# Recurrent block with a convolution: the last 64 of 320 features computed as pairs of taps, and as one product for both gates

## The diff under test

- The last 64 convolution outputs: instead of 10 products of 64 output rows and 512 columns, a half now takes 2 x 5 products of 128 output rows and 260 columns (`paired_taps`). Output rows 0 to 63 hold taps 0 and 1, rows 64 to 127 taps 2 and 3, whose sum is due 4 columns later. ScalarE copies the upper 64 rows, shifted by 4 columns, to the lower partitions (`upper`), and VectorE adds both and the bias (`add_halves`).
- The last 64 rows of the two gates are one product of 128 rows (`SHARED`), so a half has 5 gate groups of 3 products instead of 6. Their biases come from a row of ones in `conv`; ScalarE empties this bank with two activations of 64 rows.
- A gate group now contracts over the row group 2 first (`gate_group`), then 0 and 1; only the first group of a half waits for them.
- Order: in half 0 the paired taps come first, in half 1 between the two other row groups; `roots(0)` stands ahead of `upper(1)`, `add_halves(0)` behind the scans of piece 4, `add_halves(1)` behind the recurrence of half 0. The weights are laid out anew on the host, with the same number of bytes.

```diff
@@ -1846,8 +1846,8 @@
             def sb(n, shape, dt=F32):
                 return st.enter_context(nc.sbuf_tensor("R_" + n, shape, dt))
 
-            wconv = sb("wconv", [P, 10, R1])
-            wgate = sb("wgate", [P, 2, RC, R1])
+            wconv = sb("wconv", [P, 25, P])
+            wgate = sb("wgate", [P, 5, RC, P])
             w2 = sb("w2", [P, RC, C])
             hid = sb("hid", [P, CH, NB, TP])
             hid2 = sb("hid2", [P, NB, TP])
@@ -1858,12 +1858,16 @@
             lam = sb("lam", [P, 6, RC])
             ps = st.enter_context(nc.psum_tensor("R_ps", [P, 8, HALF], F32))
             zeros = sb("zeros", [P, 2 * C])
-            names = ("ld_conv ld_gate ld_w2 zeroed done evac lam_ln "
+            names = ("ld_conv ld_gate ld_w2 zeroed done evac upper_copied halves_added lam_ln "
                      "lam_ready a2_ready a_ready one_minus root_ready scan_ready").split()
             s = {n: sem("R_" + n) for n in names}
             clear_spent()
             block = st.enter_context(nc.Block())
-            G_CONV, G_GATE, G_OUT = (6, 15), (9, 18), 24
+            FIRST_ROWS, PAIRED, A_GATE, SHARED, X_GATE, G_OUT = (8, 15), (6, 16), (10, 19), (12, 21), (13, 22), 24
+            LAST_ROWS = (9, 18)
+            evac_order = [*range(6)] + [g for h in range(2) for g in (FIRST_ROWS[h], LAST_ROWS[h], A_GATE[h], A_GATE[h] + 1,
+                                                                      SHARED[h], X_GATE[h], X_GATE[h] + 1)]
+            evac_count = lambda g: evac_order.index(g) + 1
             h512 = lambda h: slice(h * HALF, (h + 1) * HALF)
 
             @block.sync
@@ -1881,7 +1885,7 @@
                 pstep.mark(pool.memset(zeros[:, :], 0.0))
                 pool.memset(hid[:, :, :, :], 0.0)
                 pstep.link(pool.memset(hid2[:, :, :], 0.0))
-                pstep.link(pool.memset(conv[64:P, 2, :], 0.0))
+                pstep.link(pool.memset(conv[64:P, 2, :], 1.0))
                 pool.memset(inp[64:P, 2, :], 0.0).then_inc(s["zeroed"], 1)
                 block_pool(pool, l + 1)
 
@@ -1908,23 +1912,32 @@
                                                  bias=vec("b1", f)[64:P, :])
                         ins.then_inc(s["evac"], 1)
 
+                def upper(h):
+                    act.wait_ge(s["done"], PAIRED[h] + 2)
+                    act.activation(pair(inp[0:64, 2, h512(h)]), ps[64:P, PAIRED[h] % 8:PAIRED[h] % 8 + 2, 4:4 + T],
+                                   ACT.Identity).then_inc(s["upper_copied"], 1)
+
                 def convolved(h, f):
-                    g, n = G_CONV[h] + f, rows[f]
+                    g = (FIRST_ROWS, LAST_ROWS)[f][h]
                     act.wait_ge(s["done"], g + 1)
-                    act.activation(conv[0:n, f, h512(h)], ps[0:n, g % 8, :], ACT.Identity,
-                                   bias=vec("convb", f)[0:n, :]).then_inc(s["evac"], 1)
+                    act.activation(conv[:, f, h512(h)], ps[:, g % 8, :], ACT.Identity, bias=vec("convb", f)).then_inc(s["evac"], 1)
 
                 def gates(h, j):
                     dst, b = ((rec, "ba"), (inp, "bx"))[j]
-                    for f in range(RC):
-                        g, n = G_GATE[h] + RC * j + f, rows[f]
+                    for f in range(2):
+                        g = (A_GATE, X_GATE)[j][h] + f
                         act.wait_ge(s["done"], g + 1)
-                        act.activation(dst[0:n, f, h512(h)], ps[0:n, g % 8, :], ACT.Sigmoid,
-                                       bias=vec(b, f)[0:n, :]).then_inc(s["evac"], 1)
+                        act.activation(dst[:, f, h512(h)], ps[:, g % 8, :], ACT.Sigmoid, bias=vec(b, f)).then_inc(s["evac"], 1)
+
+                def shared_gates(h):
+                    g = SHARED[h]
+                    act.wait_ge(s["done"], g + 1)
+                    act.activation(rec[0:64, 2, h512(h)], ps[0:64, g % 8, :], ACT.Sigmoid)
+                    act.activation(inp[0:64, 2, h512(h)], ps[64:P, g % 8, :], ACT.Sigmoid).then_inc(s["evac"], 1)
 
                 def powers(h):
                     act.wait_ge(s["lam_ready"], 1)
-                    act.wait_ge(s["evac"], G_GATE[h] + RC)
+                    act.wait_ge(s["evac"], evac_count(SHARED[h]))
                     for f in range(RC):
                         n = rows[f]
                         ins = act.activation(mul[0:n, f, h512(h)], rec[0:n, f, h512(h)], ACT.Exp, scale=lam[0:n, 5, f:f + 1])
@@ -1949,19 +1962,24 @@
                 next_piece(1)
                 first(1)
                 next_piece(2)
-                for f in range(RC):
-                    convolved(0, f)
-                    next_piece(3 + f)
+                upper(0)
+                next_piece(3)
+                convolved(0, 0)
+                next_piece(4)
+                convolved(0, 1)
+                next_piece(5)
                 gates(0, 0)
+                shared_gates(0)
                 next_piece(6)
                 gates(0, 1)
                 next_piece(7)
                 powers(0)
                 convolved(1, 0)
+                roots(0)
+                upper(1)
                 convolved(1, 1)
-                roots(0)
-                convolved(1, 2)
                 gates(1, 0)
+                shared_gates(1)
                 powers(1)
                 gates(1, 1)
                 roots(1)
@@ -1979,14 +1997,28 @@
                 dstep.link(dve.tensor_tensor(lam[:, 3, :], lam[:, 3, :], lam[:, 2, :], ALU.add))
                 dstep.mark(dve.tensor_scalar(lam[:, 4, :], lam[:, 3, :], -8.0, None, ALU.mult))
                 dve.tensor_scalar(lam[:, 5, :], lam[:, 3, :], -16.0, None, ALU.mult).then_inc(s["lam_ready"], 1)
-                block_dve(dve, l + 1)
+
+                def add_halves(h):
+                    dve.wait_ge(s["upper_copied"], h + 1)
+                    pair = lambda x: x.rearrange("p (b t) -> p b t", b=2)
+                    dve.scalar_tensor_tensor(out=pair(conv[0:64, 2, h512(h)]), in0=ps[0:64, PAIRED[h] % 8:PAIRED[h] % 8 + 2, 0:T],
+                                             scalar=vec("convb", 2)[0:64, :], in1=pair(inp[0:64, 2, h512(h)]),
+                                             op0=ALU.add, op1=ALU.add).then_inc(s["halves_added"], 1)
+
+                for i in range(NP):
+                    piece_scans(dve, l + 1, i, i % 2)
+                    if i == 4:
+                        add_halves(0)
+                    if i:
+                        piece_finish(dve, l + 1, i - 1, (i - 1) % 2)
+                piece_finish(dve, l + 1, NP - 1, (NP - 1) % 2)
                 for h in range(2):
                     dve.wait_ge(s["a2_ready"], h + 1)
                     for f in range(RC):
                         n = rows[f]
                         ins = dve.tensor_scalar(mul[0:n, f, h512(h)], mul[0:n, f, h512(h)], 1.0, -1.0, ALU.min, ALU.mult)
                     ins.then_inc(s["one_minus"], 1)
-                    dve.wait_ge(s["evac"], G_GATE[h] + 2 * RC)
+                    dve.wait_ge(s["evac"], evac_count(X_GATE[h] + 1))
                     for f in range(RC):
                         n = rows[f]
                         ins = dve.tensor_tensor(inp[0:n, f, h512(h)], inp[0:n, f, h512(h)], conv[0:n, f, h512(h)], ALU.mult)
@@ -2000,6 +2032,8 @@
                             c = slice(b * T, (b + 1) * T)
                             ins = dve.tensor_tensor_scan(inp[0:n, f, c], rec[0:n, f, c], mul[0:n, f, c], 0.0, ALU.mult, ALU.add)
                         ins.then_inc(s["scan_ready"], 1)
+                    if h == 0:
+                        add_halves(1)
                 for h in range(2):
                     for m in range(CH):
                         dve.wait_ge(s["done"], G_OUT + 2 * h + m + 1)
@@ -2011,52 +2045,81 @@
 
             @block.tensor
             def _(pe):
-                group = [0]
-
-                def product(pairs, n):
-
-                    g = group[0]
-                    group[0] += 1
+                def free(g):
+                    for h in range(2):
+                        if g - 8 in (PAIRED[h], PAIRED[h] + 1):
+                            return pe.wait_ge(s["halves_added"], h + 1)
                     if g >= 8:
-                        pe.wait_ge(s["evac"], g - 7)
+                        pe.wait_ge(s["evac"], evac_count(g - 8))
+
+                def product(g, pairs):
+                    free(g)
                     for i, (w, x) in enumerate(pairs):
-                        ins = pe.matmul(ps[0:n, g % 8, :], w, x, start=(i == 0), stop=(i == len(pairs) - 1))
+                        ins = pe.matmul(ps[:, g % 8, :], w, x, start=(i == 0), stop=(i == len(pairs) - 1))
                     ins.then_inc(s["done"], 1)
+
+                def convolution(h, f):
+                    b = slice(2 * h, 2 * h + 2)
+                    product((FIRST_ROWS, LAST_ROWS)[f][h],
+                            [(wconv[:, 10 * f + 2 * k + i, :], hid[:, i, b, 2 * k:2 * k + T]) for k in range(TAPS) for i in range(CH)]
```

(73 more changed lines are left out.)

## What the kernel has to compute

```python
B, L, D, R = (4, 256, 256, 320)          # conv_w: [R, R, 4]

h = silu(x @ w1.T + b1)                  # [B, L, 320]
# causal convolution over 4 taps that mixes all 320 features, plus conv_b
x = conv(h, conv_w) + conv_b             # [B, L, 320]
r = jax.nn.sigmoid(jnp.einsum('bld,ed->ble', x, wa) + ba)
i = jax.nn.sigmoid(jnp.einsum('bld,ed->ble', x, wx) + bx)
log_a = -C_RGLRU * r * jax.nn.softplus(lam)
a = jnp.exp(log_a)
mult = jnp.sqrt(jnp.maximum(1.0 - jnp.exp(2.0 * log_a), 0.0))
b = mult * (i * x)
_, h = jax.lax.associative_scan(combine, (a, b), axis=1)     # h[t] = a[t] h[t-1] + b[t]
out = h @ w2.T + b2                      # [B, L, 256], added to the residual
```

## Baseline

| | |
|---|---|
| Time, median of 3 executions | 1265.98 us (1264.57 to 1266.82) |
| Profiled execution: time, span | 1264.46 us, 1262.7 us |
| TensorE (PE) busy | 1174.6 us, 93% of the span |
| VectorE (DVE) busy | 918.2 us, 73% |
| ScalarE (ACT) busy | 654.2 us, 52% |
| GpSimd (POOL) busy | 529.8 us, 42% |
| Mean granted TensorE clock | 0.977 of full speed |

### Profiler output for the unedited kernel

One profiled execution on the slowest core, in us unless ns is written; L12 is line 12 of the kernel. 1 busy time (PEld: TensorE's weight loads), 2 busy tenths in 40 slices (PEclk: granted clock), 3 DMA queues, 4 the chain that ended last, 5 costly groups with the idle time before them and its releaser, 6 DMA issues. The chain is left out here.

```text
span 1262.7 us, 17290 instructions
## 1 busy us (share of the span) xinstructions
PE 1174.6 (93%) x5894; PEld 820.7 (65%) x5894; DVE 918.2 (73%) x1859; ACT 654.2 (52%) x1531; POOL 529.8 (42%) x457
## 2 busy tenths in 40 slices
PE   6989999999998999999989998999999997688998
PEld 2455656556556767433358884899999993247777
DVE  8867777676757997983453334699999999976544
ACT  3267776767655554733525442544444445914442
POOL 1057776676532231541035331355555541232561
PEclk9989999999999999999979998999999999889999
DMA  2132222121111102400155432111111102024123
GB/s 101 32 82 60 51 55 56 43 60 25 34 37 33 43 21 58 163 1 1 57 204 180 170 128 80 54 33 37 34 35 35 35 6 79 8 103 145 64 75 103
DMA packets 35494, 82.67 MB, mean 65 GB/s; under 512 B 6336, under 2 KB 17731, under 8 KB 32848
## 3 DMA queue, kind: packets, MB, share of 16 engines
q1 hardware_dynamic: 29584, 70.50, 17.7%
q0 software_dynamic: 3744, 8.98, 2.3%
q10 hardware_dynamic: 2080, 2.10, 0.5%
HBM read 61.96 MB, written 10.35 MB: 57 GB/s over the span
## 5 line engine op out<-in xcount | busy, mean ns | idle before, releaser
L196 POOL TENSOR_TENSOR sums<-scans 128x512 f32<-128x512 f32 x56 | 75.3, 1345 | 300.8 <-DVE scans L179 191.1
L603 POOL TENSOR_TENSOR probs<-probs,stats 128x512 f32<-128x512 f32 x64 | 84.8, 1325 | 105.9 <-DVE stats L775 105.9
L665 ACT ACTIVATE probs<-ps_s,stats 128x256 f32<-128x256 f32 (+1 forms) x256 | 104.4, 426 | 29.6 <-DVE stats L769 29.3
L213 DVE RECIPROCAL sums<-sums 128x256 f32<-128x256 f32 x56 | 97.4, 1740 | 21.6 <-POOL sums L201 21.6
L769 DVE CUSTOM_DVE_ANT_0 ps_s<-ps_s,mask 128x256 f32<-128x256 f32 (+1 forms) x256 | 83.2, 386 | 25.7 <-PE ps_s L901 25.4
L201 POOL TENSOR_TENSOR sums<-sums,terms 128x512 f32<-128x512 f32 x56 | 76.0, 1357 | 4.4
L2642 PE MATMUL K_ps_kvp<-K_wqkv_hi,K_xin_hi 128*128 128x256 f32 x256 | 74.7, 292 | 0.0
L672 ACT ACTIVATE probT<-ps_t 128x768 f32<-128x768 f32 x64 | 52.2, 816 | 40.7 <-PE ps_t L912 40.7
L877 PE MATMUL ps_p<-xin,wkvq 128*128 128x512 f32 x144 | 69.3, 604 | 4.0 <-ACT qraw L654 2.0
L2642 PE MATMUL K_ps_kvp<-K_wqkv_lo,K_xin_hi 128*128 128x256 f32 x256 | 72.3, 282 | 0.0
L2642 PE MATMUL K_ps_kvp<-K_wqkv_hi,K_xin_lo 128*128 128x256 f32 x256 | 72.2, 282 | 0.0
(11 more groups left out here) (496 smaller groups left out, 3395.3 us busy)
## 6 DMA issues: line engine op xcount, KB each, us to landing
E_fc<-l_fc_dram SPq DMA_DIRECT2D x16, 1024.0 KB, 7.5
qswap<-qraw SPq DMA_DIRECT2D x60, 128.0 KB, 2.3
ahead<-l_wqkv_dram SPq DMA_DIRECT2D x16, 384.0 KB, 3.2
L3we<-L_we_dram SPq DMA_DIRECT2D x8, 608.0 KB, 8.4
L0wgu<-L_w_dram SPq DMA_DIRECT2D x14, 256.0 KB, 2.6
wkvq<-w_l0a_dram SPq DMA_DIRECT2D x4, 512.0 KB, 4.1
wo<-w_l0a_dram SPq DMA_DIRECT2D x4, 512.0 KB, 3.6
chosen_out_scratch<-R_zeros SPq DMA_DIRECT2D x8, 256.0 KB, 5.5
```

What stands on the lines that cost most here:

```text
L196: pstep.mark(pool.tensor_tensor(sums[:, k, :, :], scans[:, k, :, 0, :], scans[:, k, :, 1, :], ALU.add))
L213: dstep.mark(dve.reciprocal(den, den))
L603: pool.tensor_tensor(p1, p1, rs[:, 0:2].unsqueeze(2).to_broadcast([P, 2, T]), ALU.mult)
L665: ins = act.activation(dst[:, i % 2, :], src[:, i % 2, :], ACT.Exp, bias=stats[:, g % 4, 4 + i:5 + i], scale=-1.0, accum_out=stats[:, g % ...
```

## Expected

TensorE was taken to bound the stage: two convolutions (8.6 us), one gate group (2.7) and two gaps (1.5) save 12.8 us, less 0.8 for an idle TensorE and its clock, giving 1254.0 us, range 1251.0 to 1258.5.

## Timing with the edit

The kernel now needs 1.2% less time.

| | before | changed |
|---|---|---|
| Time, median | 1265.28 us (1262.08 to 1266.82, 4 executions) | 1249.63 us (1248.23 to 1250.09, 4 executions) |
| Profiled execution, span | 1262.7 us | 1248.1 us |
| TensorE busy | 1174.6 us | 1162.8 us |
| Stage of the change, from its first product to the next stage's first | 111.19 us | 98.20 us |

The ratio of the times is 0.9883, 95% interval 0.9866 to 0.9901: the change makes the kernel 15.65 us faster.

What follows compares the result with a forecast made beforehand.

Steps and rivals of the forecast that it cites:

- What bounds the stage, and which path moves: TensorE bounds the stage almost without a gap; the end hangs on half 1's last a-gate emptying, with 12.8 us saved ahead.
- the shared bank's second activation: On ScalarE, emptying the shared gate bank needs a second activation of 0.68 us, paid back by one x gate fewer (0.6).
- Ten products of 260 columns at half price: In each half's convolution, the last row group's ten products fall from 8.7 to 4.4 us, so 4.3 us go.
- The closing waits: The 0.77 us gap on TensorE ahead of each half's gates should close; two gaps, 1.5 us.
- The price of an idle TensorE: Before the last output product, 0.8 us is taken off the gain for an idle TensorE and its clock.
- The late sum as the way to slower: If half 0's recurrence does not move forward, it holds the added sum and half 1's gates; TensorE idles some 12 us, 1270 us.

## Review

### Why the prediction had the mechanism right and the size too small

The step that failed is the size of the gain. In the stage it was summed up to 12.0 us where 13.0 were measured: the sum had no term for the changes between 128 and 64 output rows (1.0 us), put the two waits ahead of the gates at 1.5 us (2.1 measured) and the idle TensorE at 0.8 (1.24 measured). For the rest of the kernel the sum put the change at nothing, and there the first timing showed another 2.65 us, most of which did not come back when it was timed again. With the stage's 13.0 alone the time would have been 1253.0, inside the stated range; that it fell below came from outside the stage.

**What bounds the stage, and which path moves: right.** The prediction said that TensorE, nearly without gaps, sets the pace of this stage, and that the end hangs on the emptying of the first gate's last bank in the second half of the tokens. That emptying moved from 601.31 to 586.68 us, VectorE's product behind it from 610.46 to 595.79, and the stage shrank from 111.19 to 98.20 us. This is the main cause of the measured gain: less TensorE time ahead of the last gates, 13.94 us (5.33 + 3.23 + 5.38 for the convolution of the first half, its gates, and the convolution of the second half). With the shared gate product undone, but the paired taps and the new contraction order kept, the stage took 100.22 us and the kernel 1253.9 against 1264.4; so taps and order together carry 11.0 us of the stage's 13.0, and the shared gate product the other 2.0. The prediction also said that the shared bank's second activation is paid back by one gate fewer to empty: from that emptying to VectorE's product it took 9.15 us before and 9.11 after.

**Ten products of 260 columns at half price: right.** Forecast were 4.3 us less a half. In the trace the starts of 260-column records lie 0.219 us apart (twenty of them fill 522.78 to 527.17) and those of 512 columns 0.429, so ten products (20 records) fall from 8.58 to 4.38 us, 4.2 less. The records of the changed kernel by form (duration in ns, minimum/median/maximum) show how little the duration tells: 382 is not half of 592, the spacing is.

```profile
L2058 PE MATMUL R_ps<-R_hid,R_wconv x80: 590/592/592, 527.2 to 578.3; 128*128 128x512 f32 x80
L2075 PE MATMUL R_ps<-R_hid,R_wconv x40: 380/382/383, 522.8 to 570.0; 128*128 128x260 f32 x40
```

**The term that was missing: changes between 128 and 64 output columns of the array.** The prediction divided the 16.20 us of the gates by eighteen products and the 26.16 of a convolution by thirty and never asked why a gate product came out dearer (0.90 us) than a convolution product (0.87). It was the groups of 64 output rows, which use 64 output columns of the array: each start of one, and each return to 128 rows, delays the two records behind it, 0.14 us one way and 0.20 the other. The change leaves no 64-row product in the convolution or the gates. With the old kernel made to write 128 rows in every product, the number of products, their columns and their order unchanged, the gates of a half fell from 16.10 to 15.52 us and the stage from 111.19 to 110.23. The records of the gates in both (first the kernel before, then with 128 rows everywhere; durations in ns) differ in the form of the products, 48 wide and 24 narrow records before, 72 wide ones here:

```profile
L2023 PE MATMUL R_ps<-R_conv,R_wgate x72: 592/592/697, 550.1 to 608.7; 128*128 128x512 f32 x48, 128*64 128x512 f32 x24
```

```profile
L2025 PE MATMUL R_ps<-R_conv,R_wgate x72: 592/592/697, 547.6 to 604.9; 128*128 128x512 f32 x72
```

So 1.0 of the stage's 13.0 us came from a cost that the sum did not hold. The Trainium skill, "TensorEngine Tiling (Array Packing)", section Tiling Modes, says that "Changing tiling mode (not just tile) drains the TensorE"; the trace agrees in that each change delays the records, with starts 0.522 and 0.480 us apart instead of 0.429 going to 64; whether the engine drains for it, the records do not show.

**The closing waits: right, but mis-sized.** The wait ahead of each half's gates was put at 0.77 us, the idle time that the trace shows there. With each gate group's contraction order changed from 2, 0, 1 to 1, 0, 2, so that the row group that ScalarE empties last is wanted first, the waits came back with 0.87 us of idle time shown, and each cost 1.03 us between first products, because a record's modelled duration of 0.592 us reaches 0.16 us beyond the 0.429 at which the next could have started. Two waits were thus worth 2.1 us, not 1.5. Together with the missing term, and with 4.2 instead of 4.3 us for the taps of a half, this brings the 12.8 us that were forecast ahead of the first gate's last emptying to the 14.2 measured (601.31 - 586.68, less the 0.44 by which this stage began sooner).

**The price of an idle TensorE: right in kind, too small.** Forecast were 0.8 us, a figure that was not worked out from any row. TensorE ran out of work for 3.03 us ahead of the last output product, the granted clock fell to 0.50 (1.2 GHz instead of 2.4), and the stretch from VectorE's product to the next stage took 14.82 us instead of 13.58: 1.24 us. With three products whose result nobody reads in the gap the clock stayed at 1.00, the stretch took 13.58 us again and the stage 96.95. The Trainium skill, "TensorE: Matmul & The Clock Gate", section Part 1: The HAM clock gate, has the throttled clock as the default that activity releases; the traces agree, with 0.50 behind the idle gap and 1.00 where it was filled.

**The late sum as the way to slower: did not occur.** VectorE finished the added halves of the second half at 575.9 us, 2.9 us before TensorE wanted them at 578.76, close to the 3 us of slack that was forecast.

**Why the time lay below the range.** From 1265.98 us, the median of three executions, a gain of 12.0 was taken; that gave 1254.0 with 1251.0 as the low end, and 1249.63 was measured. Of the 4.4 us between, 1.0 is the stage (13.0 instead of 12.0, the terms above set off against each other), 0.7 the start (with a fourth execution the median before fell to 1265.28), and 2.65 a gain that is not in the stage (15.65 - 13.0). Timed again, the same kernel took 1250.79 us against 1264.02, a gain of 13.2 (ratio 0.9905, interval 0.9885 to 0.9925), with the stage at 98.22 us; so most of the 2.65 did not repeat, and the interval of the first timing (0.9866 to 0.9901, a gain of 12.5 to 17.0 us) holds the stage's 13.0 too. The start of 1265.98 lay 1.6 to 2.0 us above the medians of eleven executions each, 1264.4 and 1264.02. With 1264.02 and the stage's 13.0 the sum would have given 1251.0.

The kernel before alone runs from 1257.57 to 1269.25 us, and the expert stage and the last stage, which no part of the change touches, differ by up to 2.7 and 4.0 us between traces. This scatter goes in good part with TensorE's granted clock: of 22 executions of the kernel before, the four fastest (up to 1259.6 us) had a mean of 0.979 to 0.982 and the two slowest 0.975 and 0.969, and the last stage took 136.8 us at 0.95 and 132.8 to 133.3 at 0.97. Why the clock differs from one execution to the next was not tried, and a small lasting gain in the last stage is not excluded.

### What to carry to other kernels

When a group of products on TensorE comes out dearer per product than its neighbours, look at the shape of the tile before dividing: narrow output groups between wide ones pay at every change, so two 64-row remainders packed into one 128-row product save the change as well as the group. Order a contraction so that the operand that is ready last is wanted last; and read a wait's price from the distance between the first starts on either side, not from the idle time shown. When work is taken off the engine that was busy to the end, see whether it then idles just ahead of the last products: here that cost 1.24 us of the gain, which three unread products in the gap gave back in the stage (98.20 to 96.95 us), though not demonstrably in the kernel's time.

### What the runs showed of the hardware beyond what was expected

- A change of the array between 128 and 64 output columns (products with 128 and with 64 output rows) delays two records each time: starts 0.522 and 0.480 us apart going narrow, 0.522 and 0.533 going wide, against 0.429 within a run.
- An idle time of 3.03 us ahead of the same products cost 1.24 and 1.26 us in the two traces of the change (the granted clock was half for all six records of the next output product), but 0.13 us where the row group that is emptied last was wanted first in the gates: there the clock fell only after the first two of the six records had started (granted clock 0.77 and 0.81 in two stretches of 4 us, where the change had 0.50 and 0.73), and the product after them ran at full speed. The same idle time has no fixed price.
